# One order per engine for the rows phase, and three of eight experts' second quads weighed on GpSimd

### What is the reference?

```python
m = jax.nn.gelu(hn2 @ w1 + b1, approximate=False) @ w2 + b2
h = h + m
...
router_probs = jax.nn.softmax(x @ router_w + router_b, axis=-1)
top_p, top_i = jax.lax.top_k(router_probs, K)
top_p = top_p / jnp.sum(top_p, axis=-1, keepdims=True)
expert_out = jnp.einsum('bnd,edc->bnec', x, expert_w) + expert_b
gathered = jnp.take_along_axis(expert_out, top_i[..., None], axis=2)
return jnp.einsum('bnk,bnkc->bnc', top_p, gathered)
...
x = x + _L1_conv_ref(_ln_c(x), L1_conv_log_lengthscale)
```

### Which lines change?

Each engine gets a list of steps of its own, and each step has its own lag in rounds (`on(i - 4, gate, 2)` works on pair i - 4), in place of one common round for all engines. For experts 1, 4 and 7 the second quad's gate is copied by ScalarE from PSUM to a buffer in SBUF (`lift_rows`), and GpSimd multiplies rows and copy (`weigh_lifted`). The reciprocal root of the MLP's normalisation moves from twelve steps on VectorE to one power on GpSimd (`power_u`). All routing of pair 7 up to its gates (`weights`) now stands ahead of the first `weigh` in VectorE's list.

```diff
+AHEAD = 8
+
+LIFTED = (1,4,7)
...
+        def on(p, step, *more):
+
+            if 0 <= p < PAIR:
+                step(p, *more)
+
+        def before(p, e):
+
+            n = sum(x <= e for x in LIFTED)
+            return len(LIFTED) * p + n, (E - len(LIFTED)) * p + e + 1 - n
+
+        def wait_weighed(eng, p, e, lifted):
+
+            if e in LIFTED:
+                eng.wait_ge(s[lifted], before(p, e)[0])
+            else:
+                eng.wait_ge(s["weighed1"], before(p, e)[1])
...
                     for l in range(2):
-                        pe.wait_ge(s[f"weighed{l}"], E * p + e)
+                        if l == 0:
+                            pe.wait_ge(s["weighed0"], E * p + e)
+                        elif p or e:
+                            wait_weighed(pe, *((p, e - 1) if e else (p - 1, E - 1)), "lifted")
                         pe.matmul(bank(4 + l), select[:, e * P:e * P + P], pT[:, p * N2 + l * W:p * N2 + l * W + W],
                                   start=True, stop=True).then_inc(s[f"spread{l}"], 1)
...
                     pe.wait_ge(s["weighed0"], E * p + e + 1)
-                    pe.wait_ge(s["weighed1"], E * p + e + 1)
+                    wait_weighed(pe, p, e, "lift_weighed")
...
-                turn_u(0)
-                up(0)
-                up(1)
-                for i in range(2 * PAIR + 3):
-                    a, f, g, h, m, n, b, c = stages(i)
...
-                        gate(m, 0)
...
-                        gate(m, 1)
...
-                        gate(m, 2)
-                    if c is not None:
-                        turn_r(c, n)
-                    if m is not None:
-                        share(m, 0)
-                        share(m, 1)
-                        gate(m, 3)
-                        share(m, 2)
...
+                for i in range(-7, PAIR + 7):
+                    on(i + 5, up, 6)
+                    on(i + 5, down, 2)
+                    on(i + 5, down, 3)
+                    on(i - 5, share, 4)
+                    on(i + 5, up, 7)
+                    on(i - 5, gate, 7)
+                    on(i - 5, share, 5)
+                    on(i + 2, turn_parts)
+                    on(i + 5, down, 4)
+                    on(i - 5, share, 6)
+                    on(i + 6, turn_u, 1)
+                    on(i - 4, gate, 0)
+                    on(i + 5, down, 5)
+                    on(i - 5, share, 7)
+                    on(i - 4, gate, 1)
+                    on(i + 5, down, 6)
+                    on(i - 5, turn_m)
+                    on(i + 5, down, 7)
+                    on(i + 6, up, 0)
+                    on(i + 6, up, 1)
+                    on(i - 6, blur_rows)
+                    on(i + 6, up, 2)
+                    on(i - 4, gate, 2)
+                    on(i - 7, turn_r)
+                    on(i - 4, share, 0)
+                    on(i - 4, gate, 3)
+                    on(i - 4, share, 1)
+                    on(i - 6, turn_x2)
+                    on(i + 4, turn_e)
+                    on(i + 6, up, 3)
+                    on(i - 4, gate, 4)
+                    on(i + 6, down, 0)
+                    on(i - 4, share, 2)
+                    on(i + 4, route)
+                    on(i - 4, share, 3)
+                    on(i + 7, turn_u, 0)
+                    on(i - 4, gate, 5)
+                    on(i + 6, up, 4)
+                    on(i + 6, up, 5)
+                    on(i - 7, project)
+                    on(i + 6, down, 1)
+                    on(i - 4, gate, 6)
...
+                def lift_rows(p, e):
+                    act.wait_ge(s["spread1"], E * p + e + 1)
+                    act.wait_ge(s["lift_weighed"], before(p, e)[0] - 1)
+                    act.activation(lift[:, :], bank(5), ACT.Copy).then_inc(s["lifted"], 1)
...
+                def load_exp():
+                    act.wait_ge(s["gelu_done"], STEPS)
+                    act.wait_ge(s["e_tanh"], PAIR)
+                    load_table(act, "exp")
...
+                for i in range(4, PAIR + 19):
+                    if i == 16:
+                        load_exp()
+                    on(i - 18, square, "r", xr, sqr)
+                    on(i - 17, guess, "b")
+                    on(i - 6, gelu, 3)
+                    on(i - 19, keep_stats)
+                    on(i - 7, square, "e", xe, sqe)
+                    on(i - 6, gelu, 4)
+                    on(i - 5, keep_uT, 0)
+                    on(i - 6, gelu, 5)
+                    on(i - 6, gelu, 6)
+                    on(i - 16, lift_rows, 7)
+                    on(i - 6, gelu, 7)
+                    on(i - 9, keep_parts)
+                    on(i - 4, norm_u, 0)
+                    on(i - 4, norm_u, 1)
+                    on(i - 18, guess, "r")
+                    on(i - 5, gelu, 0)
+                    on(i - 7, keep_xT)
+                    on(i - 5, keep_uT, 1)
+                    on(i - 5, gelu, 1)
+                    on(i - 16, keep_m)
+                    on(i - 8, half_tanh)
+                    on(i - 15, lift_rows, 1)
+                    on(i - 17, keep_x2)
+                    on(i - 18, keep_rows, "xn3T_kept", XN3T, "r_turned")
+                    on(i - 16, square, "b", xb, sqb)
+                    on(i - 17, keep_rows, "x2T_kept", XA, "x2_turned")
+                    on(i - 5, gelu, 2)
+                    on(i - 15, lift_rows, 4)
...
+                def power_u(p):
+
+                    pool.wait_ge(s["u_var"], p + 1)
+                    if p >= 2:
+                        pool.wait_ge(s["u_normed"], 2 * (p - 1))
+                    at = (p % 2) * 2 * T
+                    pool.tensor_tensor(urs[:, at:at + 2 * T], uvar[:, :], half_p[:, :], ALU.pow).then_inc(s["u_rstd"], 1)
...
+                def weigh_lifted(p, e):
+                    pool.wait_ge(s["lifted"], before(p, e)[0])
+                    if E * p + e >= 3:
+                        pool.wait_ge(s["shared"], E * p + e - 2)
+                    if p == 0 and e == 2:
+                        pool.wait_ge(s["e_sqsummed"], PAIR)
+                    pool.tensor_tensor(half(ring[(E * p + e) % 3], 1), lift[:, :], XA[:, p * N2 + W:p * N2 + 2 * W], ALU.mult)\
+                        .then_inc(s["lift_weighed"], 1)
...
+                for i in range(-13, PAIR + 5):
+                    on(i - 5, center_r)
+                    on(i - 3, weigh_lifted, 4)
+                    on(i - 3, weigh_lifted, 7)
+                    on(i + 10, residual, 0)
+                    on(i + 8, scale_e)
+                    on(i + 13, power_u)
+                    on(i - 4, scale, "b", xb)
+                    on(i + 9, center_e)
+                    on(i - 5, scale, "r", xr)
+                    on(i - 2, weigh_lifted, 1)
+                    on(i + 7, split)
+                    on(i - 3, center_b)
+                    on(i + 10, residual, 1)
...
+                def shift_u(p):
+                    dve.wait_ge(s["u_rstd"], p + 1)
+                    if p >= 2:
+                        dve.wait_ge(s["u_normed"], 2 * (p - 1))
+                    at = (p % 2) * 2 * T
+                    dve.scalar_tensor_tensor(out=shift[:, at:at + 2 * T], in0=mv[:, :].rearrange("p (t k) -> p t k", k=2)[:, :, 0],
+                                             scalar=-1.0, in1=urs[:, at:at + 2 * T], op0=ALU.mult, op1=ALU.mult)\
+                       .then_inc(s["u_shift"], 1)
...
                 def weigh(p, e):
                     if p == 0 and e == 0:
                         dve.wait_ge(s["down_done"], STEPS)
+                    if p == 0 and e == 2:
+                        dve.wait_ge(s["e_sqsummed"], PAIR)
                     if E * p + e >= 3:
                         dve.wait_ge(s["shared"], E * p + e - 2)
-                    for l in range(2):
+                    for l in range(1 if e in LIFTED else 2):
                         dve.wait_ge(s[f"spread{l}"], E * p + e + 1)
                         dve.tensor_tensor(half(ring[(E * p + e) % 3], l), bank(4 + l), XA[:, p * N2 + l * W:p * N2 + l * W + W], ALU.mult)\
                            .then_inc(s[f"weighed{l}"], 1)
...
-                for i in range(2 * PAIR + 3):
-                    a, f, g, h, m, n, b, c = stages(i)
-                    if f is not None:
-                        add_mlp(2 * f + 1)
-                        total_e(f)
-                    if m is not None:
-                        weigh(m, 0)
-                    if g is not None:
-                        choose_first(g)
-                    ahead = i + 2 < PAIR
-                    if ahead:
-                        stats_u(i + 2)
-                    if n is not None:
-                        add_experts(n)
-                    if m is not None:
-                        weigh(m, 1)
-                    if f is not None:
-                        variance_e(f)
-                    if ahead or f is not None:
-                        if ahead:
-                            dve.wait_ge(s["u_var"], i + 3)
```

(79 more changed lines are left out.)

300 lines of the change are left out of this document (76 added, 224 removed).

### What does the profiler show before the change?

How to read it: one execution, slowest core, us unless ns; L and a number is a source line. 1 busy time by engine, 2 the same in 40 slices (tenths; PEclk the granted TensorE clock), 3 DMA queues, 4 the chain that set the end, 5 groups by cost and what they waited for, 6 DMA issues and landing times. The chain is left out here.

```text
span 695.8 us, 16242 instructions
## 1 busy us (share of the span) xinstructions
PE 550.1 (79%) x6377; PEld 398.9 (57%) x6417; DVE 481.4 (69%) x1278; ACT 359.9 (52%) x705; POOL 277.4 (40%) x277
## 2 busy tenths in 40 slices
PE   1478989898977539999999966476887877658997
PEld 1457877887866417767777742233454444325886
DVE  3557898989765192499887698787888887413443
ACT  2367777877744136666766521223444444544555
POOL 4445755675432030556556652133433433510000
PEclk9778999999999559999999996989999998968999
DMA  5500000000000100000000000000000000000212
GB/s 212 192 1 1 3 1 2 1 2 1 2 2 1 32 14 1 2 0 1 1 2 1 1 0 2 1 2 3 3 2 2 3 2 3 0 1 0 92 62 91
DMA packets 2811, 13.03 MB, mean 19 GB/s; under 512 B 304, under 2 KB 560, under 8 KB 2352
## 3 DMA queue, kind: packets, MB, share of 16 engines
q1 hardware_dynamic: 2736, 11.99, 4.6%
HBM read 7.80 MB, written 4.19 MB: 17 GB/s over the span
## 5 line engine op out<-in xcount | busy, mean ns | idle before, releaser
L854 PEld LDWEIGHTS banks<-pack,f_mid 128*128 128x128 f32 x512 | 66.8, 192 | 27.1 <-issue 26.1
L844 PE MATMUL banks<-f_hnT,pack 128*128 128x512 f32 x128 | 68.1, 617 | 2.5 <-ACT f_hnT L1075 2.5
L854 PE MATMUL banks<-pack,f_mid 128*128 128x128 f32 x512 | 68.1, 276 | 0.0
L1409 DVE TENSOR_TENSOR f_mid<-banks,XA 128x512 f32<-128x512 f32 x86 | 55.2, 684 | 12.8 <-remote 11.1
L1055 ACT ACTIVATE f_mid<-banks,pack 128x512 f32<-128x512 f32 x64 | 43.8, 685 | 33.3 <-PE banks L844 29.6
L902 PE MATMUL banks<-f_pT,select 128*128 128x512 bf16 x89 | 33.7, 413 | 32.8 <-DVE f_mid L1409 19.6
L1628 DVE TENSOR_TENSOR H<-XA,Y 128x128 f32<-128x128 f32 x64 | 23.8, 372 | 36.5 <-ACT Y L1595 36.5
L1595 ACT ACTIVATE Y<-banks,r_bias 128x64 f32<-128x64 f32 x128 | 33.3, 311 | 26.1 <-PE banks L1578 26.1
L407 ACT ACTIVATE a_xm<-banks 64x512 f32<-64x512 f32 x32 | 36.3, 1135 | 18.0 <-PE banks L238 17.4
L902 PEld LDWEIGHTS banks<-f_pT,select 128*128 128x128 bf16 x128 | 10.9, 99 | 53.6 <-DVE f_mid L1409 29.2
L1570 PE MATMUL banks<-XN3T,r_wxsT 128*128 128x128 f32 (+1 forms) x124 | 40.0, 413 | 0.2 <-ACT r_wxsT L1588 0.2
(11 more groups left out here) (239 smaller groups left out, 1391.4 us busy)
## 6 DMA issues: line engine op xcount, KB each, us to landing
out<-H SPq DMA_DIRECT2D x7, 512.0 KB, 2.6
XA<-in_x SPq DMA_DIRECT2D x1, 2048.0 KB, 7.1
pack<-in_pack SPq DMA_DIRECT2D x1, 1483.0 KB, 5.7
XA<-in_x SPq DMA_DIRECT2D x2, 512.0 KB, 5.5
XA<-in_x SPq DMA_DIRECT2D x1, 1024.0 KB, 4.5
pack<-in_pack SPq DMA_DIRECT2D x1, 626.0 KB, 4.8
pack<-in_pack SPq DMA_DIRECT2D x1, 579.0 KB, 3.6
f_select<-in_select SPq DMA_DIRECT2D x1, 512.0 KB, 3.6
```

Source lines behind the costliest of these rows:

```text
L844: pe.matmul(bank(1 + g % 3), w["w1"][:, k * P:k * P + P], half(hnT, q % 2), start=True, stop=True)\
L854: mm = pe.matmul(bank(4 + q % 2)[:, t * D:t * D + D], mid[:, at:at + P], w["w2"][:, k * D:k * D + D], start=(k == 0 and t == 0), stop=(k = ...
L1409: dve.tensor_tensor(half(ring[(E * p + e) % 3], l), bank(4 + l), XA[:, p * N2 + l * W:p * N2 + l * W + W], ALU.mult)\
```

### How long did it take before?

| what | before |
| --- | --- |
| median of 3 runs | 695.84 us |
| profiled execution: its own time / its span | 697.58 us / 695.8 us |
| busy in the span: PE / DVE / ACT / POOL | 550.1 / 481.4 / 359.9 / 277.4 us |
| MLP rounds, 340 to 360 us: PE / DVE / ACT / POOL busy | 19.14 / 17.77 / 13.37 / 12.15 us |
| expert rounds, 520 to 540 us: PE / DVE / ACT / POOL busy | 15.90 / 17.32 / 9.22 / 8.03 us |
| 420 to 440 us: PE / DVE busy, granted TensorE clock | 12.85 / 13.83 us, 0.74 |

### What did the forecast say?

VectorE was taken as the fullest engine of the expert rounds (17.32 of 20 us), TensorE next at 15.90. Terms of -36 (experts), +22 (routing) and -2 (start) sum to -16, so 680 us, 669 to 694 with 8 chances in 10.

### Faster or slower?

Faster: a run takes 3.7% less time than it did.

The changed kernel takes 672.64 us (median of 4 runs, 668.09 to 673.97) against 696.82 us for the kernel before (4 runs, 695.75 to 700.33): a ratio of 0.963, 95% interval 0.958 to 0.969, so 24.2 us less. The profiled executions have spans of 672.2 and 695.8 us, 23.6 us apart.

What follows compares the result with a forecast made beforehand.

Steps and rivals of the forecast that it cites:

- -36 (experts): All expert rounds: 14 + 17 + 6 x 17.5 = 136 us in place of 172.4, so 36 us less.
- +22 (routing exposed): Between last MLP sum and first weighing: pair 7's routing lies open, 23 us where 1.4 lay, so 22 more.
- -2 (start): Start of the phase: the power on GpSimd shortens it by about 2 us.
- The MLP rounds, full on TensorE, and the tail stay.: MLP rounds and the kernel's tail: no change in time, as TensorE is full in the MLP rounds.
- the saving of 2.05 us a round: Expert rounds: three of sixteen weighings of 684 ns leave VectorE for GpSimd, 2.05 us a round.
- 17.5 us for a late round: Late expert rounds: 17.5 us each, from 20.2; TensorE's 15.9 forbids much less.
- reordering should also take some of VectorE's 2.7 us of waits: Expert rounds: the new order removes part of VectorE's 2.7 us of waits; no size given for the part.
- The rival in the forecast: Expert rounds: idle lowers TensorE's clock, gate banks hold late rounds at 19.5 us, routing takes 30; 704 us; slower had 0.07.
- Its first part: Exposed routing, from the last MLP sum to pair 7's root: 9.6 us, as in the kernel before.
- The second part: Exposed routing after the root: scaling 2.05, transposing 1.07, keeping 1.02, routing 1.97, choices 5, weights 1.5, hand-overs about 1 us.
- The first two expert rounds: Start of the experts: they lose the routing and come to about 14 and 17 us, from 26.3 and 23.0.

### Why the time fell in the range, and which steps of the prediction failed

The main cause of the gain is the new order of the engines' steps, in the expert rounds and in the MLP rounds, and not the weighings moved to GpSimd. With only the orders of TensorE and VectorE in the expert rounds put into the kernel before, it took 680.7 us for 696.2 us; with the weighings moved back to VectorE the changed kernel took 672.7 us, the same as with them on GpSimd (672.6). In the MLP rounds the new order works together with the power on GpSimd: with the root back on VectorE the changed kernel took 682.6 us, so that 10 of the 24.2 us hang on the power. The orders in the expert rounds (15.4 us), the MLP rounds (14.9) and the start (2.7) add up to more than 24.2 us, because the exposed routing takes some back: 7.4 us when it alone was exposed in the kernel before.

**The total.** Forecast were 680 us and a gain of 16, in a range of 669 to 694; measured 672.6 us and a gain of 24.2. The forecast terms were -36 (experts), +22 (routing exposed), -2 (start) and nothing for the MLP rounds. The two traces give -32.9, +26.9, -2.7 and -14.9. The three terms that were forecast make -8.7 us together, about half of the 16 forecast. That the gain came out above the forecast and not at half of it is owed to the MLP rounds, which the forecast had at nothing: the time fell near 680 us in part by luck.

**The step that failed outright: "The MLP rounds, full on TensorE, and the tail stay."** The MLP rounds took 14.9 us less (the distance from first to last MLP sum went from 141.5 to 126.6 us). A busy TensorE (19.14 of 20 us) was read as one with no time to give back. Its matmuls are pipelined and their ends modelled: 100 us of the MLP rounds hold 658 of them after the change and 611 before, with the clock at 2.4 GHz both times. A part of the missing time was two waits a round, 0.86 us together, for GpSimd's normalised rows. Moving only TensorE's transposes and routing one MLP step later in the kernel before shortened the MLP rounds from 19.5 to 18.5 us and the kernel from 697.4 to 689.6 us. The Trainium skill, "Perfetto Trace Analysis", section "Identifying the Most-Contended Engine", says that matmul busy share does not measure how near TensorE is to its roofline, and sends the reader to the share of the peak FLOPs that is reached and to the busy share of weight loads instead. This case agrees: over those 100 us the matmul busy time rose by 3% (95.6 to 98.4 us) and that of the weight loads by 7% (72.4 to 77.2), nearer to the 8% more matmuls.

**The power on GpSimd was priced for the start alone, at 2 us.** The start is 2.7 us shorter, but most of the power's worth lies in two MLP rounds in which VectorE had no room: with the root back on VectorE the changed kernel took 682.6 us, and those rounds 24.7 and 21.8 us for 20.5 and 17.3. TensorE waited 5.8 us in one go there, and its granted clock fell to 1.2 GHz meanwhile and stayed there for some of the work behind the wait. From first to last MLP sum the new order without the power takes 136.5 us, the old order with only the transposes and routing later 133.9, the changed kernel 126.6 and the kernel before 141.5. So the new order by itself gives 5.0 of the 14.9 us and 9.9 come with the power; what the power gives in the old order was not measured. Of the order's part, an estimated 3.0 us are the transposes and routing of pair 6, which now stand behind TensorE's last MLP step (1.07 + 1.97 us at the full clock).

**The weighings moved to GpSimd (the lifting): the saving of 2.05 us a round did not come.** The forecast had three of sixteen weighings leave VectorE for GpSimd and took 17.5 us for a late round. The late round went from 20.2 to 18.3 us, for another reason than was given: with all weighings back on VectorE it is 18.3 us too. Two things took the saving. GpSimd's work held up VectorE's short steps (0.18 us became 0.75 and 0.89), so that VectorE is busy 17.32 us a round without lifting and still 16.95 with it. And when GpSimd's three multiplications were cut to 16 of 512 columns, VectorE's busy time fell to 15.65 us and the round still took 18.0 us, with VectorE waiting for gates. The step "reordering should also take some of VectorE's 2.7 us of waits" was given no size of its own; it was the whole of the gain there: with nothing lifted, VectorE's idle time in a late round is 0.9 us, for 2.7 in the kernel before. The rival in the forecast, that the single gate banks and not VectorE's load pace the late rounds, named a wait that does lie right under VectorE's load, though not at the 19.5 us it gave; that it is the banks' being single was not tested. Its total of 704 us is not all accounted for either: the two sizes it names, late rounds of 19.5 us and a routing of 30, make about 698 us, and TensorE's low clock in the first expert rounds has no size. That clock was low (0.79 of the full one from 421 to 440 us), but those rounds came as forecast.

**Why both orders are needed.** The two engines hand work back and forth 16 times a round, eight experts for two quads. As the lists read, TensorE's new order lets a gate go out ahead of a share that used to stand before it. VectorE's new order adds up the experts one weighing later, when the last share, ScalarE's copy and TensorE's transposes, which that sum needs, have had time to run. The waits bear this out: with TensorE's order alone (689.4 us) VectorE stood 1.49 us for the transposed sum, with VectorE's alone (696.2 us) 1.1 to 2.4 us for a gate, with both (680.7 us) 0.6 us in all. Putting only the next round's first two gates ahead, and adding up the experts one weighing later, gave 694.4 us for 697.7 and late rounds of 20.0 us.

**The exposed routing: right in kind, 5 us short.** The forecast was that pair 7's routing would lie open between the last MLP sum and the first weighing, 23 us long. The hole came to 28.3 us. Its first part, up to the end of pair 7's root, takes 13.6 us (393.0 to 406.6) where the 9.6 us of the kernel before had been carried over: VectorE first finishes pair 5's choice, so that pair 7's sum begins 2.5 us after the last MLP sum, and then has pair 5's weights and pair 6's first choice to do. The second part takes 14.7 us where about 13.6 had been added up, and here the clock counts. TensorE had no matmul from 396.5 to 402.8 us, its granted clock fell meanwhile, and it was at 1.2 GHz from 400 to 421 us: pair 7's transposes took 2.21 us for 1.07 and its routing 3.62 for 1.97, 2.8 us more, while the other steps of this part came 1.7 us shorter than forecast. The first two expert rounds came out as forecast, 14.7 and 16.5 us for 14 and 17. Delaying the experts by three rounds in the kernel before shows that the exposure by itself is a loss: 26.5 us of hole, 19.1 us paid back, and 700.1 us for 697.4 by the medians. The changed kernel gains in spite of it.

TensorE and its clock in the hole of the kernel after (timeline; the columns are start, length, engine, line, operation, with the wait before it in brackets):

```profile
408.02 2.21 PE L891 MATMUL banks<-pack,f_xe 128*128 128x128 f32 x8 [4.21 <-POOL f_xe L1210]
...
411.34 3.62 PE L898 MATMUL banks<-pack,XA 128*128 128x32 f32 x16 [1.11 <-ACT XA L1098]
```

### What carries over to other kernels?

When two engines hand small pieces back and forth in strict order, look at what stands ahead of each hand-over in both lists before moving work to a third engine: here two reordered lists were worth 15.4 us and three lifted products nothing. A busy TensorE is read by how many matmuls a stretch holds and by what the first one of a group waited for, not by its busy share. Ask of every step that leaves a full engine in which rounds that engine is full; the power was worth 10 us, most of it in two rounds that had no room left.

### What did the runs show of the hardware?

GpSimd and VectorE got in each other's way by whole instructions. A VectorE step of 32 columns from SBUF to SBUF, 0.18 us elsewhere, took 0.75 us and ended 0.03 us after the GpSimd multiplication that was running when it came; another took 0.89 us and ended 0.05 us after the pair of GpSimd operations beside it:

```profile
526.83 0.89 DVE L138 TENSOR_TENSOR f_r_a<-f_r_guess,f_r_nv 128x32 f32<-128x32 f32 x1
```

```profile
525.61 2.06 POOL L1282 TENSOR_TENSOR f_res<-f_res,f_b_rstd 128x512 f32<-128x512 f32 x2
```

The reductions (1.21 us) and the weighings with one operand in PSUM (0.68 us) took the same time with and without GpSimd beside them. The Trainium skill, "SBUF — State Buffer", section "Who interferes with whom", describes a port pair of SBUF that the two engines share: an instruction of VectorE that uses both port pairs locks it for its whole length against GpSimd, or waits for as long as GpSimd holds it, and one with two inputs in SBUF contends with GpSimd's reads. It says that an instruction with at most one input in SBUF outside those modes, and a reduction on trn2, do not contend. The stretched steps and the untouched reductions and weighings agree with it.

GpSimd's product of two full 128x512 fp32 operands took 1.27 us, where subtractions and products of the same size with one operand broadcast over 32 columns took 1.05 us; the forecast had used the second figure. A power over 8 columns took 1.65 us on GpSimd.

TensorE's granted clock fell twice where the engine had stood without a matmul, and the work behind was slow: in the changed kernel between 396.5 and 402.8 us, after which 16 routing matmuls took 3.62 us for 1.97, and with the root back on VectorE in a wait of 5.8 us, after which two MLP matmuls took 1.91 us for 1.02.
